# Halving the weight-cast slices, five staging buffers, and weight loads moved to SyncE's queue

**Profiler page.** How to read it: one execution, slowest core, us unless ns; L and a number is a source line. 1 busy time by engine, 2 the same in 40 slices (tenths; PEclk the granted TensorE clock), 3 DMA queues, 4 the chain that set the end, 5 groups by cost and what they waited for, 6 DMA issues and landing times.

```text
span 4249.4 us, 36936 instructions; the slowest of 8 cores (4216.7 to 4249.4 us)
## 1 busy us (share of the span) xinstructions
PE 2811.1 (66%) x13681; PEld 1367.9 (32%) x13920; DVE 694.2 (16%) x1237; ACT 296.4 (7%) x461; POOL 290.4 (7%) x538
## 2 busy tenths in 40 slices
PE   0421122221022286999996999996999996999995
PEld 0110000000000032444463444454444444444444
DVE  3222222222212242000004100004100003100003
ACT  0000000000000001110001110001101000100100
POOL 1111122111111120000000000000000000000000
PEclk9965566665566688999998999998999998999998
DMA  5687787777687734434443434434444444444342
GB/s 138 193 221 215 216 227 224 217 204 205 198 217 205 209 87 136 167 143 156 156 151 130 162 146 159 150 147 139 158 150 159 147 150 139 149 158 157 140 159 90
DMA packets 315618, 708.86 MB, mean 167 GB/s; under 512 B 67168, under 2 KB 231072, under 8 KB 288816
## 3 DMA queue, kind: packets, MB, share of 16 engines
q1 hardware_dynamic: 93440, 398.50, 26.1%
q0 software_dynamic: 74544, 207.26, 18.0%
q10 hardware_dynamic: 147456, 100.73, 8.1%
HBM read 588.91 MB, written 113.25 MB: 165 GB/s over the span
## 4 chain that ended last, share of the span: by engine, by line
PE 59%; DMA 23%; DVE 8%; ACTq 4%; issue 3%; DVEq 2%; POOL 1%; ACT 1%; SPq 0%; POOLq 0%
PE ps L166 56%; DMA h1s<-wstgb 7%; DMA h2s<-wstgb 7%; ACTq L253 3%; DVE wstgb L239 3%; PE ps L164 3%; DMA xstg<-x 2%; DMA w2s<-wstgb 2%; DVEq L60 1%; DMA wstgf<-h 1%; DMA w3s<-wstgb 1%; DVE sqs L296 1%; DVE stats L298 1%; POOL x1bf L368 1%; DMA w1s<-wstgb 1%
## 5 line engine op out<-in xcount | busy, mean ns | idle before, releaser
L166 PE MATMUL ps<-xwh,Fh 128*128 128x512 bf16 x536 | 218.7, 408 | 1216.2 <-DVE xwl L280 1215.8
L166 PE MATMUL ps<-gT,hsl 128*128 128x512 bf16 x3888 | 872.1, 379 | 8.6 <-DVE gT L445 4.5
L166 PE MATMUL ps<-uT,hsl 128*128 128x512 bf16 x3887 | 871.6, 379 | 8.5 <-ACT uT L474 4.3
L166 PEld LDWEIGHTS ps<-gT,hsl 128*128 128x128 bf16 x3968 | 388.0, 98 | 473.6 <-issue 6.3
L166 PEld LDWEIGHTS ps<-uT,hsl 128*128 128x128 bf16 x3968 | 388.0, 98 | 473.4 <-issue 6.1
L166 PE MATMUL ps<-x1T,wsl 128*128 128x512 bf16 x1751 | 431.6, 384 | 153.4 <-ACT tmpf L440 116.2
L166 PEld LDWEIGHTS ps<-xwh,Fh 128*128 128x128 bf16 x544 | 56.3, 103 | 1293.9 <-issue 1238.9
L239 DVE CAST wstgb<-wstgf 128x1024 bf16<-128x1024 f32 x352 | 244.4, 694 | 900.3 <-DMA h2s<-wstgb 344.0
L532 DVE TENSOR_TENSOR y<-ps,s3bt 128x256 f32<-128x256 f32 x64 | 27.2, 424 | 1977.5 <-PE ps L164 1977.5
L166 PEld LDWEIGHTS ps<-x1T,wsl 128*128 128x128 bf16 x1792 | 176.8, 99 | 368.7 <-issue 163.0
L166 PE MATMUL ps<-hsl,gT 128*128 128x256 bf16 x1984 | 223.8, 273 | 3.9 <-ACT gT L503 3.9
(11 more groups left out here) (49 smaller groups left out, 784.8 us busy)
## 6 DMA issues: line engine op xcount, KB each, us to landing
wstgf<-h POOLq DMA_DIRECT2D x256, 512.0 KB, 5.7
hsl<-h1s SPq DMA_DIRECT2D x64, 2048.0 KB, 8.0
hsl<-h2s SPq DMA_DIRECT2D x64, 2048.0 KB, 7.9
wstgf<-w POOLq DMA_DIRECT2D x96, 512.0 KB, 6.1
h2s<-wstgb ACTq DMA_DIRECT2D x512, 64.0 KB, 4.1
wsl<-w1s SPq DMA_DIRECT2D x32, 1024.0 KB, 5.0
wsl<-w2s SPq DMA_DIRECT2D x32, 1024.0 KB, 7.0
hsl<-w3s SPq DMA_DIRECT2D x16, 2048.0 KB, 8.3
```

What stands on the lines that cost most here:

```text
L166: sc.run("tensor", lambda t, a=lt, b=rh, o=out_ap, s=st: t.matmul(o, a, b, start=s, stop=False))
```

**Starting point.**

| what | value |
|---|---|
| time of the kernel, undisturbed run | 4267.97 us |
| median of the 2 timed runs (4267.97 and 4693.48) | 4480.72 us |
| profiled execution, time | 4251.04 us |
| profiled execution, span of its slowest core | 4249.4 us |
| PE, DVE, POOL busy share of the span | 66%, 16%, 7% |
| casts on DVE (L239) | 352, from 33.6 to 1486.3 us |

**Task.**

```python
def _L0_attn_ref(x, filt):
    batch, seq, dim = x.shape
    L = filt.shape[0]
    pad = seq + L - 1
    xt = jnp.swapaxes(x, 1, 2)
    fx = jnp.fft.rfft(xt, n=pad, axis=-1)
    ff = jnp.fft.rfft(filt[::-1], n=pad)
    conv = jnp.fft.irfft(fx * ff, n=pad, axis=-1)
    conv = conv[:, :, L - 1:L - 1 + seq]
    return jnp.swapaxes(conv, 1, 2)
...
    h = jax.nn.silu(_tlin(x, w1_w, w1_s)) * _tlin(x, w2_w, w2_s)
    h = jax.nn.gelu(_tlin(h, h1_w, h1_s), approximate=False)
    h = jax.nn.gelu(_tlin(h, h2_w, h2_s), approximate=False)
    return _tlin(h, w3_w, w3_s)
...
x = L0_attn_x                                     # (4, 4096, 1024) f32
x = _layernorm(x + _L0_attn_ref(x, L0_attn_filt), axis=-1)
x = _layernorm(x + _L0_ffn_ref(x, ...), axis=-1)  # w1, w2: 4096x1024; h1, h2: 4096x4096; w3: 1024x4096, f32
```

**Change tried.** A cast job now covers 512 columns instead of 1024, so there are 704 jobs; `emit_casts(1)`, `emit_casts(32)`, `emit_casts(16)` and `emit_casts(4)` keep their counts. There are five float32 and five bfloat16 staging buffers instead of three and two. The float32 loads of the filter and the weights are issued by SyncE instead of GpSimd, and the loads of x for the convolution by GpSimd instead of ScalarE. In h1 and h2 of the first quarter the casts are emitted behind each block's matmuls instead of ahead of them, and the matmul groups rotate over four PSUM banks instead of two. The layer norm squares two halves of a row instead of four quarters.

```diff
-    sqs = sb("sqs", [128, D // 4], F32)
+    sqs = sb("sqs", [128, D // 2], F32)
...
-    wstgf = [sb(f"wstgf{i}", [128, 1024], F32) for i in range(3)]
-    wstgb = [sb(f"wstgb{i}", [128, 1024], BF16) for i in range(2)]
+    wstgf = [sb(f"wstgf{i}", [128, 512], F32) for i in range(5)]
+    wstgb = [sb(f"wstgb{i}", [128, 512], BF16) for i in range(5)]
...
-        for c0 in range(0, O, 1024):
-            w = min(1024, O - c0)
+        for c0 in range(0, O, 512):
+            w = min(512, O - c0)
...
-            sl = i % 3
-            bsl = i % 2
-            sc.waits("gpsimd", wstgf_slot[sl].r)
-            e_l = sc.run("gpsimd", lambda g, srch=srch, ic=ic, c0=c0, w=w, sl=sl:
+            sl = i % 5
+            sc.waits("sync", wstgf_slot[sl].r)
+            e_l = sc.run("sync", lambda g, srch=srch, ic=ic, c0=c0, w=w, sl=sl:
                          g.dma_start(wstgf[sl][:, 0:w], srch[ic * 128:(ic + 1) * 128, c0:c0 + w]), inc=s_wld[sl], k=16)
...
             sc.wait("vector", e_l)
-            sc.waits("vector", wstgb_slot[bsl].r)
-            e_c = sc.comp("vector", lambda v, w=w, sl=sl, bsl=bsl: v.tensor_copy(wstgb[bsl][:, 0:w], wstgf[sl][:, 0:w]), inc=s_ve)
+            sc.waits("vector", wstgb_slot[sl].r)
+            e_c = sc.comp("vector", lambda v, w=w, sl=sl: v.tensor_copy(wstgb[sl][:, 0:w], wstgf[sl][:, 0:w]), inc=s_ve)
...
             for j in range(w // obw):
                 ob = c0 // obw + j
                 if wq is None:
                     qe = "sync" if (cast_state["wq"] % 2 == 0) else "scalar"
                     cast_state["wq"] += 1
                 else:
                     qe = wq
                 sc.wait(qe, e_c)
-                last = sc.run(qe, lambda s, dst=dst, ob=ob, ic=ic, bsl=bsl, j=j, obw=obw:
-                              s.dma_start(dst[ob, :, ic, :], wstgb[bsl][:, j * obw:(j + 1) * obw]), inc=s_wwr[bsl], k=16)
+                last = sc.run(qe, lambda s, dst=dst, ob=ob, ic=ic, sl=sl, j=j, obw=obw:
+                              s.dma_start(dst[ob, :, ic, :], wstgb[sl][:, j * obw:(j + 1) * obw]), inc=s_wwr[sl], k=16)
...
-        sc.waits("scalar", xst_slot[sl].r)
-        ev = sc.run("scalar", lambda g, w=w, sl=sl: g.dma_start(xstg[sl][:], x_h[w * 128:(w + 1) * 128, :]), inc=s_xst[sl], k=16)
+        sc.waits("gpsimd", xst_slot[sl].r)
+        ev = sc.run("gpsimd", lambda g, w=w, sl=sl: g.dma_start(xstg[sl][:], x_h[w * 128:(w + 1) * 128, :]), inc=s_xst[sl], k=16)
...
         for ob in range(HID // 256):
             sl = ob % 2
-            if q == 0:
-                emit_casts(16)
             sc.waits("sync", cast_grp_ev("h1", ob, 256))
...
-                bank = 4 * (og % 2) + 2
+                bank = (2, 3, 6, 7)[og % 4]
...
             hsl_slot[sl].r = [last_e]
+            if q == 0:
+                emit_casts(16)
```

More of the change, by code:

```diff
@@ L119, in build_nc @@
     s_x1r = [S(f"s_x1r{i}") for i in range(2)]
-    s_wld = [S(f"s_wld{i}") for i in range(3)]
-    s_wwr = [S(f"s_wwr{i}") for i in range(2)]
+    s_wld = [S(f"s_wld{i}") for i in range(5)]
+    s_wwr = [S(f"s_wwr{i}") for i in range(5)]
     s_tx1 = S("s_tx1")
@@ L185, in build_nc @@
     ld_total = (s_ld, s_ld.n)
-    wstgf_slot = [Slot() for _ in range(3)]
-    wstgb_slot = [Slot() for _ in range(2)]
+    wstgf_slot = [Slot() for _ in range(5)]
+    wstgb_slot = [Slot() for _ in range(5)]
     sc.comp("vector", lambda v: v.memset(cpool[:, 0:1], -0.5))
@@ L195, in build_nc @@
     for c in range(WIN):
-        sl = c % 3
-        sc.waits("gpsimd", wstgf_slot[sl].r)
-        e_l = sc.run("gpsimd", lambda g, c=c, sl=sl: g.dma_start(wstgf[sl][:, 0:128], F_h[c, :, :]), inc=s_wld[sl], k=16)
+        sl = c % 5
+        sc.waits("sync", wstgf_slot[sl].r)
+        e_l = sc.run("sync", lambda g, c=c, sl=sl: g.dma_start(wstgf[sl][:, 0:128], F_h[c, :, :]), inc=s_wld[sl], k=16)
         wstgf_slot[sl].w = e_l
@@ L237, in emit_casts @@
             sc.wait("vector", e_l)
-            sc.waits("vector", wstgb_slot[bsl].r)
-            e_c = sc.comp("vector", lambda v, w=w, sl=sl, bsl=bsl: v.tensor_copy(wstgb[bsl][:, 0:w], wstgf[sl][:, 0:w]), inc=s_ve)
+            sc.waits("vector", wstgb_slot[sl].r)
+            e_c = sc.comp("vector", lambda v, w=w, sl=sl: v.tensor_copy(wstgb[sl][:, 0:w], wstgf[sl][:, 0:w]), inc=s_ve)
             wstgf_slot[sl].r = [e_c]
-            wstgb_slot[bsl].w = e_c
-            wstgb_slot[bsl].r = []
+            wstgb_slot[sl].w = e_c
+            wstgb_slot[sl].r = []
             last = None
@@ L251, in emit_casts @@
                 sc.wait(qe, e_c)
-                last = sc.run(qe, lambda s, dst=dst, ob=ob, ic=ic, bsl=bsl, j=j, obw=obw:
-                              s.dma_start(dst[ob, :, ic, :], wstgb[bsl][:, j * obw:(j + 1) * obw]), inc=s_wwr[bsl], k=16)
-            wstgb_slot[bsl].r = [last]
+                last = sc.run(qe, lambda s, dst=dst, ob=ob, ic=ic, sl=sl, j=j, obw=obw:
+                              s.dma_start(dst[ob, :, ic, :], wstgb[sl][:, j * obw:(j + 1) * obw]), inc=s_wwr[sl], k=16)
+            wstgb_slot[sl].r = [last]
             if grp_end:
@@ L259, in cast_grp_ev @@
     def cast_grp_ev(name, ob, obw):
-        return cast_grp[(name, (ob * obw // 1024) * 1024)]
+        return cast_grp[(name, (ob * obw // 512) * 512)]
     xst_slot = [Slot() for _ in range(2)]
@@ L293, in ln_chain @@
         sc.comp("vector", lambda v: v.tensor_reduce(stats[:, so:so + 1], ytile[:], AX.X, ALU.add))
[L294 to L300, removed]
+        sc.comp("vector", lambda v: v.tensor_tensor(sqs[:], ytile[:, 0:D // 2], ytile[:, 0:D // 2], ALU.mult))
+        sc.comp("vector", lambda v: v.tensor_reduce(stats[:, so + 1:so + 2], sqs[:], AX.X, ALU.add))
+        sc.comp("vector", lambda v: v.tensor_tensor(sqs[:], ytile[:, D // 2:D], ytile[:, D // 2:D], ALU.mult))
+        sc.comp("vector", lambda v: v.tensor_reduce(stats[:, so + 2:so + 3], sqs[:], AX.X, ALU.add))
+        sc.comp("vector", lambda v: v.tensor_add(stats[:, so + 1:so + 2], stats[:, so + 1:so + 2], stats[:, so + 2:so + 3]))
         sc.comp("vector", lambda v: v.tensor_scalar(stats[:, so + 2:so + 3], stats[:, so:so + 1], cpool[:, 2:3], None, ALU.mult))
@@ L484, in build_nc @@
             sl = ob % 2
-            if q == 0:
-                emit_casts(4)
             sc.waits("sync", cast_grp_ev("h2", ob, 256))
@@ L506, in build_nc @@
             hsl_slot[sl].r = [last_e]
+            if q == 0:
+                emit_casts(4)
         uT_rd = (s_pe, s_pe.n)
```

**Effect.** The edit cost 13.5% of the run time.

The changed kernel is slower: the ratio to the kernel before is 1.1345, with a 95% interval from 1.1298 to 1.1393. Its fastest timed run took 4829.92 us against 4247.08 us, and the profiled execution 4857.56 us against 4251.04 us. In 9 of the 11 timed executions of the changed kernel the cores of one die ran at a lower granted clock and took longer, so its median, 4992.93 us, is no measure of the change, and all other times and ratios here are of executions or cores without that.

The account below looks back on a forecast made before the run. The prediction took weight casts to set the convolution's pace. Terms +450, about even, -380 and +110 (convolution about 180 us later), then +300 and some 20 saved, took 4268 to 4720 us, range 4480 to 4950.

Parts of the forecast that it names:

- h1 jobs serialised, +450 us: Convolution: one load in flight on SyncE, about 3.4 us a job; 256 h1 jobs take 870 us where 128 took 420.
- w1 and w2 about even, because their loads go in pairs: Convolution: the w1 and w2 jobs go in pairs, 1.9 us each, for about no change.
- The rest of the convolution, -380 + 110 us: After h1 jobs: 145 jobs take 250 us against 630 (-380); five formerly cast-free tiles and queued x loads add 110.
- x loads behind eight stores on GpSimd: Convolution: x loads queue behind eight stores on GpSimd; part of +110 us, shared with five tiles that had no casts.
- Left-over jobs in h1 of the first quarter, +300 us: First quarter's h1: 175 jobs left over make a block 14 + 20 + 8 = 42 us for 11 blocks, +300 us.
- Bank rotation and shorter squares, 20 us: The later bank rotation and the shorter layer-norm squares together save some 20 us.
- The strongest case for the other side: h1 loads not serialised, DMA full, casting some 250 us shorter, leftover jobs hidden behind TensorE: about 4050 us; faster 6%.

**Why the prediction was right, and where its terms were off.**

**The main cause.** The change put the weight loads on SyncE, which also issues writes that wait for the casts of these loads. SyncE issues them in the order of the program, so each load of h1 left only after the cast before it, five buffers or not: a period of 4.1 us a job, 1234 us for the 256 jobs (94 GB/s) where the same bytes had taken 491 us (219 GB/s). Moving only the writes of w1, w2 and h1 to ScalarE, with the loads left on SyncE, gave 494 us for the h1 jobs and 3960.7 us for the kernel instead of 4829.9, with half slices, five buffers and the x loads as in the changed kernel. Moving only the loads to SyncE in the kernel before gave 4739.7 us, 12% slower. Against the changed kernel with weight and x loads on their old queues (span 3890.8 us) the new queues cost 965 us of 4855.9; all the rest of the change is a gain of 8%.

**The sum.** I predicted 4720 us, that is +452 us on 4268; the ratio 1.1345 makes it about 4842 us, +574. Direction, mechanism and range (4480 to 4950) held. That the total came so near is in part luck, since its misses cancel: h1 and w1 with w2 were 358 us too low, the rest of the convolution and the left-over jobs 208 us too high. The terms:

- *h1 jobs serialised, +450 us:* measured +743 (1234 - 491). That stretch holds the layer norms of eight tiles instead of four, which I had left in the next term (4 x 14 = 56 us); with them it is 506, 237 us too low. The mechanism was right, the size was not. I drew a line through the landing times of 2 MB and 1 MB loads and read 2.75 us at 256 KB; from issue to cast it was 3.2 us, the issues on SyncE and the cast added 0.9 us, and a tile had 23 us beside its casts instead of 14 ((1234 - 256 x 4.1) / 8), of which 9.7 us were the wait for x.
- *w1 and w2 about even, because their loads go in pairs:* wrong, +121 us. A pair takes 5.4 us where I had 3.8. Loading only from SyncE in the kernel before delayed them by 125 us as well.
- *The rest of the convolution, -380 + 110 us:* measured -489 (279 - 768), against -326 with those 56 us taken out. The -380 rests on a wrong count: behind its h1 jobs the kernel before has 160 jobs (128 of h2, 32 of w3) and not 192, that is 528 us at my 3.3 us instead of 630. With the right count my own prices give 4822 us for the kernel. Then these jobs cost more than I priced, 654 us with their tiles (836 to 1490), and 106 us of tiles without casts followed, which the even spread swallows; I had booked these tiles as a cost.
- *x loads behind eight stores on GpSimd,* part of the 110: a loss of some 34 us in the h1 jobs. VectorE waited 77.7 us for x there over 8 tiles, 9.7 us a tile; in the kernel before it was 22.0 us over 4 tiles, 5.5 us a tile, and with both load queues put back 43.9 us over 8. Over the whole kernel the wait still fell, from 172.6 to 138.2 us, by what it saved before the h1 jobs (31.9 us instead of 100.6).
- *Left-over jobs in h1 of the first quarter, +300 us:* measured +255. A block took 37.7 us, 42 predicted. 87 us of it are again SyncE, which issued the next slice only behind the cast loads: with the cast loads on GpSimd the stage fell from 478 to 391 us. In the 168 us that stay (391 - 223) TensorE waited 144.5 us for activations, behind the cast writes on ScalarE, and its matmuls took 243.9 us instead of 220.4 at a granted clock of 0.81 instead of 1.00. Casting everything in the convolution instead, by `emit_casts(44)`, gave 4820.7 us, so the leftover is a loss in its own stage but hardly one in the kernel: the jobs cost 218 us in the convolution and 256 us behind it.
- *Bank rotation and shorter squares, 20 us:* 21 us in the last three quarters (2060 to 2039). TensorE's waits between quarters, for activations that stand behind the layer norm, fell from 116.2 to 99.3 us, and VectorE's busy time from 225.9 to 211.0 us, which fits the squares. Before, TensorE had idled only 6.3 us in all at the h1 matmuls and 6.4 us at those of h2 there, so the banks had nearly nothing to free. No run took one without the other.

**The strongest case for the other side** was that the h1 loads would not be serialised, giving about 4050 us. That condition was then made by hand, in two ways: with the writes moved to ScalarE the kernel took 3960.7 us, with the load queues put back 3888.1. So I had priced it 90 to 160 us too high, and not for the reasons that the runs show: the DMA share in the h1 jobs rose to 0.81 and 0.82 and not to full, these jobs took as long as before (494 and 488 us against 491), and the left-over jobs did not hide behind TensorE (h1 of the first quarter took 483 and 391 us against 223). The direction of the whole forecast hung on reading the order of SyncE's instructions from the program.

The Trainium skill, "DMA: Bandwidth & Descriptors", section "Issuing engines are not separate DMA queues", says that starting DMAs from several engines saves only the time to initiate them, usually little beside the DMA itself. For the bytes this case agrees: with half slices the h1 jobs took 488 us with the loads on GpSimd and 494 us with them on SyncE and no write between them. The Trainium skill, on the same page in section "Anatomy of one DMA — SWDGE (gpsimd) path", also says that a semaphore wait is done by the issuing sequencer before it dispatches. In this case that wait was worth 870 us: the choice of issuing engine decides which waits a load stands behind.

**Open:** with the old load queues and all casts in the convolution the casts end 156 us earlier than before. The h2 casts alone took 453 us there (781.2 to 1234.4) instead of 525 (840.9 to 1366.3), at 247 GB/s instead of 205, and VectorE waited 92.5 us instead of 344.0 for the buffers of earlier h2 writes. The even spread is hardly the reason, since it put more of the convolution beside those casts (570 weight loads of TensorE instead of 408); whether it was the five buffers or the half slices was not separated. In the first quarter, whether ScalarE's writes came late for their bytes or for their place ahead of the activations was not isolated either.

**What to carry to other kernels.**

More staging buffers give depth only if the engine that issues the loads can run ahead; list that engine's instructions in order and look for a wait on the consumer of the same load. Here loads and the writes of their results had to be on different issuing engines, and a latency-bound period is priced from issue to use plus every issue in the loop, not from the slope of large transfers. A DMA share that fell while the stage grew (0.78 to 0.37) was here the sign of loads that are not asked for, rather than of a slow path.

**What the runs showed that I had not expected.**

- A lone 256 KB load took 3.2 us from its issue to the start of the cast, although the DMA engines were busy for only 0.37 of the stage, at 94 GB/s; with loads issued far ahead the bytes of the same jobs flowed at 234 and 237 GB/s.
- Casts beside the dense matmuls cost less than casts in the convolution: with the old load queues the 175 left-over jobs lengthened h1 of the first quarter by 169 us, 0.97 us each, at 256 GB/s, against 247 us, 1.41 us each, in the convolution.
- TensorE paid for its waits twice. In an h1 block of the changed kernel's first quarter the first group of 32 matmuls after a wait of 21 us took 9.55 us, at a granted clock of 0.74, and the second 6.70 us, at 1.00. At the second group's clock the first would be 7.1 us (9.55 x 0.74), so the clock accounts for nearly all of the difference.
